# A graph-network kernel: TensorE's progress counted in larger units

## The chip, the cores and the metric

The kernel runs on one core of a Trainium2 chip. The metric is the device time of one execution in microseconds (us), median of several runs. TensorE does the matrix products, VectorE and ScalarE the elementwise work, GpSimd the gathers by index, SyncE the plain loads and stores.

## The reference

12500 nodes with 128 features, 200000 edges sorted by destination. Each edge brings the transformed features of its source node and an embedding of its type; a segment sum over the destinations makes the message of a node; a GRU cell and a layer norm follow.

```python
src_h = h[src] @ W_msg.T + b_msg
emb = edge_embed[jnp.clip(edge_type, 0, NUM_EDGE_TYPES)]
msg = src_h + emb
messages = jax.ops.segment_sum(msg, dst, num_segments=num_nodes)
h_new = _gru_cell(messages, h[:num_nodes], W_ih, W_hh, b_ih, b_hh)
x = _layernorm(x + h_new)
```

Destinations are dense at low node numbers (the destination is 12500 times the square of a uniform number), so the kernel treats the first 3328 nodes apart.

## The kernel before

**Sparse part.** 764 tiles of 128 edges, in 191 groups of G = 4. GpSimd gathers the source rows of each tile (`gather`, L587 to L593) into a ring of RING = 23 slots. VectorE makes one-hots of the destinations (L830) and types (L832), up to AHEAD = 3 groups ahead. TensorE multiplies: three bf16 parts per tile (L1051; plain f32 at L1047 for the first 22 groups), then four matmuls for the types (L1056). VectorE adds the group's sums to a ring of nodes (L877, item "GA").

**Dense part.** For the first 3328 nodes TensorE counts how often each source occurs. 1684 slots of 128 edges each (item "B") go through two one-hots, `ohk` (L848, L851) and `ohl` (L854), which VectorE makes for OB = 4 slots at once in a ring of KB = 12 slots; TensorE multiplies them into 3 PSUM banks of counts (L1069), with 108 columns per node, MOST = 4 nodes per bank. A window of nodes can need several slots; `pieces(e)` tells which banks a slot writes, and `BANK_LAST` the last slot of each of the 832 banks. ScalarE copies a finished bank (L1199). For each block of 128 nodes (26 blocks) 98 matmuls of 384 columns (L1083, item "F") multiply the counts of the block before with the resident features, VectorE adds three parts (L889, item "S"), TensorE turns the sum (L1094) and ScalarE copies it (L1208, L1209).

**GRU and layer norm.** 49 blocks of 256 nodes, in stages: TensorE L1012, L1026, L1029; VectorE L784 to L818; ScalarE L1176, L1179, L1184; SyncE loads and stores.

**Order.** `schedule()` writes one list, ITEMS, of all of this; every engine walks it in order and waits on counting semaphores. VectorE's one-hots of a slot group are issued right after the item two groups ahead of it in the list (the `ahead` table), behind whatever stands on its queue. What TensorE tells the others is: `s_used` (one per sparse tile; GpSimd waits for it before it reuses a ring slot, L589), `s_grp` (one per sparse group; VectorE waits for it at L829 and L873), `s_kd` (one per slot of counts; VectorE waits for it at L842 before it overwrites a ring slot, ScalarE at L1196 before it copies a bank).

Of the kernel before, what the change touches and what calls it, by code (L numbers as in the profile page):

```python
# [7 lines left out]
G = 4  # L8
# [21 lines left out]
OB = 4  # L30
KB = 3 * OB
# [18 lines left out]
AHEAD = 3  # L50
# [73 lines left out]
SLOTS_N = len(DS)  # L124
# [15 lines left out]

BANK_LAST = {b: e for e in range(SLOTS_N) for b, _, _, _ in pieces(e)}

def slot_table():
# [156 lines left out]
def gnn_kernel(nc, x, xT, xN, srcT, dstT, typT, dstG, dstC, dstS, dstB, rec, srcA, typA, dstE, low, table, masks,  # L302
               wmsg, bmsg, embT, wihT, whhT, bih, bhh, out):
    ctx = ExitStack()
    with ctx:
# [98 lines left out]
        def late(n):  # L404
# [27 lines left out]

        names = ("s_idx s_gl s_dt s_tl s_lb s_w s_io s_id s_d s_mg s_sg s_bg s_fl s_tab s_dc s_so "
                 "s_blk s_ptr s_z s_bad s_sum s_prm s_tm s_te s_cp s_si s_st "
                 "s_bi s_em s_cn s_used s_oh s_grp s_acc s_ok s_kd s_eb s_fd s_toh s_tr s_sl s_main "
                 "s_e18 s_wp s_wc s_xn s_hh s_pm s_rz s_t2 s_n s_y s_mv s_sd s_ln s_xc s_p1 s_xe s_p2 s_xl s_xw s_nid s_sc s_tt s_xt").split()
        S = {n: sem(n) for n in names}
        s_g = [sem(f"s_g{i}") for i in range(RING)]
# [184 lines left out]
        def _(v):  # L623
# [196 lines left out]
            with v.If(bad == 0):  # L820
                settle()
                regs = {}

                def prepare(it):
                    if it[0] == "G":
                        g = it[1]
                        b, w = g % AHEAD, WG[g]
                        if g >= AHEAD:
                            v.wait_ge(S["s_grp"], g - AHEAD + 1)  # L829
                        v.tensor_tensor(onehots(g)[0], rel[:, g, :].unsqueeze(2).to_broadcast([P, G, w]),  # L830
                                        count_up[:, 0:w].unsqueeze(1).to_broadcast([P, G, w]), ALU.is_equal)
                        v.tensor_tensor(tohb[:, b, 0:G * ND2].rearrange("p (g u t) -> p g u t", u=2, t=NT),  # L832
                                        typ[:, g * G:g * G + G].unsqueeze(2).unsqueeze(3).to_broadcast([P, G, 2, NT]),
                                        count_up[:, 0:NT].unsqueeze(1).unsqueeze(1).to_broadcast([P, G, 2, NT]),
                                        ALU.is_equal).then_inc(S["s_oh"], 1)
                    elif it[0] == "B":
                        a = it[1]
                        group = range(a, min(a + OB, SLOTS_N))
                        if a % (4 * P) == 0:
                            v.wait_ge(S["s_te"], 3 * (a // (4 * P) + 1))  # L840
                        if a >= KB:
                            v.wait_ge(S["s_kd"], a - KB + len(group))  # L842
                        k, m = len(group), max(DS[e][1] for e in group)

                        nodes = ohk[:, a % KB:a % KB + k, 0:m * HC].rearrange("p k (d c) -> p k d c", c=HC)
                        numbers = count_up[:, 0:m * HC].rearrange("p (d c) -> p d c", c=HC)

                        v.tensor_tensor(  # L848
                            nodes[:, :, :, HT:HC], numbers[:, :, HT:HC].unsqueeze(1).to_broadcast([P, k, m, HI]),
                            key[:, a:a + k, :].unsqueeze(2).to_broadcast([P, k, m * HI // 2, 2]), ALU.is_equal)  # L850
                        v.tensor_tensor(  # L851
                            nodes[:, :, :, 0:HT], numbers[:, :, HT:2 * HT].unsqueeze(1).to_broadcast([P, k, m, HT]),
                            sort[:, a:a + k].unsqueeze(2).unsqueeze(3).to_broadcast([P, k, m, HT]), ALU.is_equal)
                        v.tensor_tensor(  # L854
                            ohl[:, a % KB:a % KB + k, :].rearrange("p k (c t) -> p k c t", t=2),
                            count_up[:, 0:P].rearrange("p (c t) -> p c t", t=2).unsqueeze(1).to_broadcast([P, k, P // 2, 2]),
                            lo[:, a:a + k, :].unsqueeze(2).to_broadcast([P, k, P // 2, 2]),
                            ALU.is_equal).then_inc(S["s_ok"], 1)

                def load_bases(table, at, k, hi):  # L860
                    _, vals = nc.values_load_multi_w_load_instructions(
                        table[0:1, at:at + k], engines=[ET.DVE], min_val=0, max_val=hi,
                        skip_runtime_bounds_check_because="the least destination of a group is a node")
                    return vals

                def consume(it):
                    seen = BEFORE[it]
                    if it[0] == "GA":
                        g = it[1]
                        if g % 4 == 0:  # L870
                            for j, q in enumerate(load_bases(gbI, g, min(4, GROUPS - g), R - 1)):
                                regs[g + j] = q
                        v.wait_ge(S["s_grp"], g + 1)  # L873
                        if seen:
                            v.wait_ge(S["s_acc"], seen)
                        d = ring[:, :, bass.ds(regs[g], WG[g])]
                        v.tensor_tensor(d, d, g2[:, :, 0:WG[g]], ALU.add).then_inc(S["s_acc"], 1)  # L877
                    elif it[0] == "wrap":
                        v.wait_ge(S["s_acc"], seen)
                        m = ring[:, :, 0:W]  # L880
                        v.tensor_tensor(m, m, ring[:, :, R:R + W], ALU.add).then_inc(S["s_acc"], 1)
                        v.wait_ge(S["s_acc"], seen + 1)
                        v.memset(ring[:, :, R:R + W], 0.0).then_inc(S["s_acc"], 1)
                    elif it[0] == "S":
                        q = it[1]
                        v.wait_ge(S["s_fd"], q + 1)
                        if q:
                            v.wait_ge(S["s_tt"], q)
                        v.tensor_reduce(added[:, :], psf[:, 0:3 * H].rearrange("p (c f) -> p f c", c=3), AX, ALU.add  # L889
                                        ).then_inc(S["s_sc"], 1)  # L890
                    elif it[0] == "keys":
                        dense_keys(it[1])
                    elif it[0] == "weights":
                        weights()
                    elif it[0] in STAGES or it[0] == "zero":
                        final(*it, False, BEFORE[(it[0], it[1])] if it[0] == "cn" else seen)

                ahead = {}
                for kind, back in (("G", AHEAD - 1), ("B", KB // OB - 1)):
                    own = [it for it in ITEMS if it[0] == kind and (kind == "G" or it[1] % OB == 0)]  # L900
                    for a, it in enumerate(own):
                        if kind == "G":
                            ahead.setdefault(("GA", own[a - back][1]) if a >= back else None, []).append(it)
                        else:
                            ahead.setdefault(own[a - back] if a >= back else ("G", 0), []).append(it)
                for it in ahead[None]:
                    prepare(it)
                for it in ITEMS:
                    consume(it)
                    for nxt in ahead.get(it, []):  # L910
                        prepare(nxt)
# [36 lines left out]
        def _(pe):  # L948
# [84 lines left out]
            with pe.If(bad == 0):  # L1033
                pe.wait_ge(S["s_id"], 2)
                for it in ITEMS:
                    if it[0] == "G":
# [6 lines left out]
                        for j in range(G):  # L1043
# [5 lines left out]
                            else:  # L1049
                                for c in range(3):  # L1050
                                    ins = pe.matmul(g2[:, 0, 0:w], xg[:, p % RING, c * H:(c + 1) * H], oh16[:, j, :],  # L1051
                                                    start=(j == 0 and c == 0), stop=(j == G - 1 and c == 2),
                                                    skip_group_check=True)
                            ins.then_inc(S["s_used"], 1)
                        for j in range(G):
                            ins = pe.matmul(g2[:, 1, 0:w], tohb[:, g % AHEAD, j * ND2:j * ND2 + P], oh16[:, j, :], start=False,  # L1056
                                            stop=(j == G - 1), skip_group_check=True)
                        ins.then_inc(S["s_grp"], 1)
                    elif it[0] == "B":
                        e = it[1]  # L1060
                        _, _, k, tiles = DS[e]
# [4 lines left out]
                        for bank, held, d, m in pieces(e):  # L1066
                            if bank >= NB and held == 0 and k == 0:
# [1 line left out]
                            ins = pe.matmul(psb[:, bank % NB, held * HC:(held + m) * HC], ohl[:, e % KB, :],  # L1069
                                            ohk[:, e % KB, d * HC:(d + m) * HC], start=(k == 0), stop=(k == tiles - 1),  # L1070
                                            skip_group_check=True)
                        ins.then_inc(S["s_kd"], 1)
                    elif it[0] == "F":
                        _, q, f = it
                        if f == 0:
# [43 lines left out]
        def _(act):  # L1119
# [66 lines left out]
            with act.If(bad == 0):  # L1186
                for it in ITEMS:
                    if it[0] == "turn":
                        turned(it[1])
                    elif it[0] == "B":  # L1190
                        e = it[1]
                        for bank, _, _, _ in pieces(e):
                            if BANK_LAST[bank] != e:
                                continue
                            q, n = bank * MOST // FB, bank * MOST % FB
                            act.wait_ge(S["s_kd"], e + 1)  # L1196
                            if q >= 2 and n == 0:
                                act.wait_ge(S["s_fd"], q - 1)
                            act.copy(Bb[q % 2][:, :, n:n + MOST],  # L1199
                                     psb[:, bank % NB, 0:MOST * HC].rearrange("p (d h) -> p h d", h=HC)  # L1200
                                     ).then_inc(S["s_eb"], 1)
# [92 lines left out]
```

## Time and profile before

| | |
|---|---|
| median of 3 runs | 1033.03 us (1032.25 to 1034.47) |
| the profiled execution | 1032.54 us, span 1030.4 us |
| mean granted TensorE clock | 0.969 |
| TensorE matmul busy | 945.4 us (92%) |
| VectorE busy | 837.7 us (81%) |
| GpSimd busy | 761.5 us (74%) |
| ScalarE busy | 636.9 us (62%) |

Busy time counts an engine's instructions, not its waits, and says nothing of who waits for whom: for that one reads the view of waits, and the order of time at single places. A matmul's printed duration is longer than its step, since matmuls are pipelined; the distance from one start to the next is what it takes. Lines of several matmuls in a row are merged, with their count behind the x.

### The profile page before, as it was taken

To read this page: it belongs to the slowest core of one execution; us is meant where nothing else is said; L and a number is where in the kernel's file an instruction comes from. 1 tells how busy PE (TensorE), PEld (TensorE's weight loads), DVE (VectorE), ACT (ScalarE), POOL (GpSimd) and SP (SyncE) were. 2 spreads that over 40 slices of the span, in tenths; PEclk is the share of its full clock that TensorE was granted. 3 is DMA by queue.
4 is the path that set the end of the run, shared out by engine and by line. 5 is a ranking of instruction groups with operands and counts; after the bars stand their busy time and mean duration, and the time that the engine had idled before them with its cause. 6 is when DMAs were issued, how large, how long until landed. Compare 5 with 4: busy or idle time off the path is not lost.

```text
span 1030.4 us, 23001 instructions
## 1 busy us (share of the span) xinstructions
PE 945.4 (92%) x8241; PEld 626.6 (61%) x8241; DVE 837.7 (81%) x2672; ACT 636.9 (62%) x1215; POOL 761.5 (74%) x807
## 2 busy tenths in 40 slices
PE   5679899999999999999999999999999999899983
PEld 2247556666666666666666666666666666566651
DVE  8657698888888988888889888889887888798544
ACT  4664255666565766667667676666666766675532
POOL 7777777777777777777777777777777777777770
PEclk8985899999999999999999999999999999999997
DMA  8879223333343334333334334333343334343341
GB/s 259 240 212 348 52 65 91 96 94 97 93 112 91 100 95 111 96 95 101 104 94 112 94 96 109 96 98 109 94 111 95 104 102 110 94 111 102 101 121 36
DMA packets 95665, 116.97 MB, mean 114 GB/s; under 512 B 20027, under 2 KB 81271, under 8 KB 95544
## 3 DMA queue, kind: packets, MB, share of 16 engines
q0 software_dynamic: 36608, 75.94, 27.9%
q1 hardware_dynamic: 57080, 37.80, 12.3%
q10 hardware_dynamic: 1856, 1.68, 0.7%
q8 instruction: 68, 1.11, 0.5%
q14 instruction: 53, 0.43, 0.1%
HBM read 99.34 MB, written 16.00 MB: 112 GB/s over the span
## 4 chain that ended last, share of the span: by engine, by line
PE 68%; DVE 12%; issue 6%; ACT 5%; DMA 5%; POOL 3%; SPq 1%; DVEq 0%; ACTq 0%
PE psf L1083 30%; PE psb L1069 12%; PE pAB L1012 5%; PE pAB L1026 5%; PE psg L1051 5%; POOL xg L590 3%; PE psg L1047 3%; DVE ohk L848 2%; PE psg L1056 2%; DVE ohl L854 2%; PE pAB L1029 2%; ACT mem L1199 2%; DMA arena<-in_x 1%; DMA xg<-x_split,idx 1%; DVE ohk L851 1%
## 5 line engine op out<-in xcount | busy, mean ns | idle before, releaser
L590 POOL DMA_INDIRECT xg<-x_split,idx x676 | 643.7, 952 | 206.0 <-issue 175.9
L1083 PE MATMUL psf<-mem 128*128 128x384 bf16 x2548 | 563.3, 327 | 6.1 <-ACT arena L1209 5.3
L1199 ACT CAST mem<-psb 128x432 f16<-128x432 f32 x832 | 404.2, 521 | 224.2 <-PE psb L1069 220.0
L1069 PE MATMUL psb<-ohk,ohl 128*128 128x108 bf16 (+3 forms) x1801 | 386.0, 257 | 20.7 <-DVE ohl L854 13.0
L848 DVE TENSOR_TENSOR ohk<-table_bank,prm 128x392 bf16<-128x392 f16 (+3 forms) x421 | 259.8, 617 | 35.5 <-PE psb L1069 34.1
L1083 PEld LDWEIGHTS psf<-mem 128*128 128x128 f16 x2548 | 219.2, 98 | 105.2 <-issue 17.5
L1069 PEld LDWEIGHTS psb<-ohk,ohl 128*128 128x128 bf16 x1801 | 166.2, 99 | 143.8 <-DVE ohl L854 22.2
L854 DVE TENSOR_TENSOR ohl<-table_bank,prm 128x512 bf16<-128x512 f16 x421 | 173.7, 413 | 0.0
L590 POOL DMA_INDIRECT xg<-in_x,idx x88 | 84.6, 962 | 27.4 <-issue 21.0
L851 DVE TENSOR_TENSOR ohk<-table_bank,sort 128x40 bf16<-128x40 f16 (+3 forms) x421 | 102.1, 243 | 0.0
L877 DVE TENSOR_TENSOR mem<-mem,psg 128x120 f32 (+10 forms) x191 | 55.9, 293 | 54.1 <-PE psg L1056 52.6
L1051 PE MATMUL psg<-ohs,xg 128*128 128x56 bf16 (+9 forms) x2028 | 96.0, 195 | 4.3 <-issue 2.9
L1051 PEld LDWEIGHTS psg<-ohs,xg 128*128 128x128 bf16 x2028 | 86.2, 97 | 19.3 <-issue 3.5
L830 DVE TENSOR_TENSOR ohs<-rel,table_bank 128x240 f32<-128x240 f16 (+10 forms) x191 | 83.3, 436 | 0.8 <-DVE flag L738 0.8
L1012 PE MATMUL pAB<-whh,xb 128*128 128x384 f32 x188 | 69.4, 492 | 0.0
L1176 ACT ACTIVATE arena<-pAB 128x512 f32<-128x512 f32 x47 | 28.1, 597 | 60.8 <-PE pAB L1029 60.7
L1184 ACT ACT_TABLE_LOAD x48 | 61.6, 1283 | 0.8
L1176 ACT ACT_TABLE_LOAD x48 | 61.6, 1283 | 0.8
L1056 PE MATMUL psg<-ohs,tohb 128*128 128x60 bf16 (+10 forms) x764 | 56.6, 196 | 0.0
L1026 PE MATMUL pAB<-wihc,mem 128*128 128x384 f32 x140 | 51.8, 493 | 0.7 <-DVE cnts L770 0.7
L784 DVE TENSOR_TENSOR arena<-pAB,arena 128x256 f32<-128x256 f32 x47 | 19.8, 421 | 36.7 <-ACT arena L1176 36.6
L1029 PE MATMUL pAB<-emw,cnts 128*128 128x512 f32 x94 | 43.4, 543 | 0.0
(148 smaller groups left out, 797.0 us busy)
## 6 DMA issues: line engine op xcount, KB each, us to landing
xg<-x_split,idx POOLq DMA_INDIRECT x676
x_split<-mem SPq DMA_DIRECT2D x24, 384.0 KB
xb<-in_xT SPq DMA_DIRECT2D x49, 128.0 KB
arena<-in_x SPq DMA_DIRECT2D x24, 256.0 KB, 7.2
arena<-in_xN SPq DMA_DIRECT2D x47, 128.0 KB
out<-arena SPq DMA_DIRECT2D x18, 128.0 KB
out<-spill SPq DMA_DIRECT2D x17, 128.0 KB
out<-spill SPq DMA_DIRECT2D x112, 8.0 KB
```

What stands on the lines that cost most here:

```text
L590: pool.indirect_dma_start(out=xg[:, p % RING, :] if split else xg32(p % RING), out_offset=None, in_=x_d if split else x, in_offset=bass.In ...
L830: v.tensor_tensor(onehots(g)[0], rel[:, g, :].unsqueeze(2).to_broadcast([P, G, w]), count_up[:, 0:w].unsqueeze(1).to_broadcast([P, G, w]), ...
L848: v.tensor_tensor(nodes[:, :, :, HT:HC], numbers[:, :, HT:HC].unsqueeze(1).to_broadcast([P, k, m, HI]), key[:, a:a + k, :].unsqueeze(2).to ...
L851: v.tensor_tensor(nodes[:, :, :, 0:HT], numbers[:, :, HT:2 * HT].unsqueeze(1).to_broadcast([P, k, m, HT]), sort[:, a:a + k].unsqueeze(2).u ...
L854: v.tensor_tensor(ohl[:, a % KB:a % KB + k, :].rearrange("p k (c t) -> p k c t", t=2), count_up[:, 0:P].rearrange("p (c t) -> p c t", t=2) ...
L1012: ins = pe.matmul(pAB[:, s, H:4 * H], xb[:, i % 2, s * P:(s + 1) * P], whh[:, :], start=True, stop=False, skip_group_check=True)
L1026: pe.matmul(pAB[:, s, 0:3 * H], sums[:, s * P:(s + 1) * P], wihc[:, :], start=False, stop=False, skip_group_check=True)
L1051: ins = pe.matmul(g2[:, 0, 0:w], xg[:, p % RING, c * H:(c + 1) * H], oh16[:, j, :], start=(j == 0 and c == 0), stop=(j == G - 1 and c == 2 ...
L1069: ins = pe.matmul(psb[:, bank % NB, held * HC:(held + m) * HC], ohl[:, e % KB, :], ohk[:, e % KB, d * HC:(d + m) * HC], start=(k == 0), st ...
L1083: pe.matmul(psf[:, 0:3 * H], Bb[q % 2][0:kk, HT + h, :], xs[0:kk, h, :, :].rearrange("p c f -> p (c f)"), start=(h == 0), stop=(h == HI - ...
L1176: act.activation(rz[:, :, :], pAB[:, :, H:3 * H], ACT.Sigmoid).then_inc(S["s_rz"], 1)
L1199: act.copy(Bb[q % 2][:, :, n:n + MOST], psb[:, bank % NB, 0:MOST * HC].rearrange("p (d h) -> p h d", h=HC)).then_inc(S["s_eb"], 1)
```

## The change

`then_inc(S["s_kd"], 1)` stands only on slots in `TOLD`: the last slot of each bank, and a fourth slot in a row without one (880 of 1684). `TOLD_BY[e]` is the count that says that slot e is done. The signal of every sparse tile goes; the last matmul of a group adds G = 4 to `s_used`, which VectorE's waits on the group now use too, and `s_grp` is gone.

```diff
 BANK_LAST = {b: e for e in range(SLOTS_N) for b, _, _, _ in pieces(e)}
+
+
+def told_slots():
+    ends, told, since = set(BANK_LAST.values()), [], 0
+    for e in range(SLOTS_N):
+        since += 1
+        if e in ends or since == OB:
+            told.append(e)
+            since = 0
+    return told
+
+
+TOLD = frozenset(told_slots())
+TOLD_BY = [1 + sum(t < e for t in TOLD) for e in range(SLOTS_N)]
...
                         if g >= AHEAD:
-                            v.wait_ge(S["s_grp"], g - AHEAD + 1)
+                            v.wait_ge(S["s_used"], G * (g - AHEAD + 1))
...
                         if a >= KB:
-                            v.wait_ge(S["s_kd"], a - KB + len(group))
+                            v.wait_ge(S["s_kd"], TOLD_BY[a - KB + len(group) - 1])
...
-                        v.wait_ge(S["s_grp"], g + 1)
+                        v.wait_ge(S["s_used"], G * (g + 1))
...
-                            ins.then_inc(S["s_used"], 1)
                         for j in range(G):
                             ins = pe.matmul(g2[:, 1, 0:w], tohb[:, g % AHEAD, j * ND2:j * ND2 + P], oh16[:, j, :], start=False,
                                             stop=(j == G - 1), skip_group_check=True)
-                        ins.then_inc(S["s_grp"], 1)
+                        ins.then_inc(S["s_used"], G)
...
-                        ins.then_inc(S["s_kd"], 1)
+                        if e in TOLD:
+                            ins.then_inc(S["s_kd"], 1)
...
-                            act.wait_ge(S["s_kd"], e + 1)
+                            act.wait_ge(S["s_kd"], TOLD_BY[e])
```

## Rows read from the trace of the kernel before

**Rows 1.** The page: busy time of each engine, and the chain that ended last.
```profile
PE 945.4 (92%) x8241; PEld 626.6 (61%) x8241; DVE 837.7 (81%) x2672; ACT 636.9 (62%) x1215; POOL 761.5 (74%) x807
...
PE 68%; DVE 12%; issue 6%; ACT 5%; DMA 5%; POOL 3%; SPq 1%; DVEq 0%; ACTq 0%
```

**Rows 2.** The view of waits, GpSimd's gathers: total us, times, longest us.
```profile
POOL xg L590 <- issue: 196.9, 646, 0.3
POOL xg L590 <- PE psg L1051: 29.6, 97, 0.3
```

**Rows 3.** Order of time, GpSimd, the last gather: start, us, what [idle before].
```profile
1004.69 0.94 POOL L590 DMA_INDIRECT xg<-x_split,idx  x1 [0.30 <-issue]
```

**Rows 4.** Order of time, TensorE, the last sparse group.
```profile
1009.32 0.65 PE L1051 MATMUL psg<-ohs,xg 128*128 128x88 bf16 x12
```

**Rows 5.** Order of time, two fourth tiles: their gathers and the groups that use them.
```profile
200.41 0.95 POOL L590 DMA_INDIRECT xg<-x_split,idx  x1 [0.30 <-issue]
...
204.43 0.25 PE L1051 MATMUL psg<-ohs,xg 128*128 128x56 bf16 x3 [0.64 <-DMA xg<-x_split,idx]
...
647.38 0.94 POOL L590 DMA_INDIRECT xg<-x_split,idx  x1 [0.30 <-issue]
...
649.79 0.60 PE L1051 MATMUL psg<-ohs,xg 128*128 128x76 bf16 x12
```

**Rows 6.** Order of time, TensorE: steps with and without signals.
```profile
158.19 0.54 PE L1069 MATMUL psb<-ohk,ohl 128*128 128x108 bf16 x8
...
158.57 1.52 PE L1012 MATMUL pAB<-whh,xb 128*128 128x384 f32 x4
...
400.02 0.26 PE L1069 MATMUL psb<-ohk,ohl 128*128 128x216 bf16 x1
400.11 0.49 PE L1083 MATMUL psf<-mem 128*128 128x384 bf16 x2
400.43 0.52 PE L1051 MATMUL psg<-ohs,xg 128*128 128x64 bf16 x12
400.79 0.28 PE L1056 MATMUL psg<-ohs,tohb 128*128 128x64 bf16 x4
```

**Rows 7.** One line's view: the matmuls of the count slots.
```profile
L1069 PE MATMUL psb<-ohk,ohl x1801: 208/255/479, 83.5 to 965.4; 128*128 128x108 bf16 x92, 128*128 128x216 bf16 x47, 128*128 128x432 bf16 x30, 128*128 128x324 bf16 x12
```

**Rows 8.** Order of time, 158 to 169 us: TensorE's slots and VectorE's one-hots.
```profile
160.42 0.34 DVE L848 TENSOR_TENSOR ohk<-table_bank,prm 128x392 bf16<-128x392 f16 x1
...
161.91 0.26 DVE L877 TENSOR_TENSOR mem<-mem,psg 128x104 f32 x1 [0.71 <-PE psg L1056]
...
162.38 0.22 DVE L832 TENSOR_TENSOR tohb<-typ,table_bank 128x72 bf16<-128x72 f16 x1
...
163.81 0.26 PE L1069 MATMUL psb<-ohk,ohl 128*128 128x108 bf16 x2
...
164.10 0.36 DVE L848 TENSOR_TENSOR ohk<-table_bank,prm 128x392 bf16<-128x392 f16 x1 [1.49 <-PE psb L1069]
...
167.43 0.35 DVE L848 TENSOR_TENSOR ohk<-table_bank,prm 128x392 bf16<-128x392 f16 x1
...
167.81 0.41 DVE L854 TENSOR_TENSOR ohl<-table_bank,prm 128x512 bf16<-128x512 f16 x1
...
168.46 0.21 PE L1069 MATMUL psb<-ohk,ohl 128*128 128x108 bf16 x1
```

**Rows 9.** The view of waits: 160-600 us, 600-965 us, and (VectorE) whole span.
```profile
PE psb L1069 <- DVE ohl L854: 4.7, 7, 0.9
PEld psb L1069 <- DVE ohl L854: 10.4, 18, 1.3
...
PE psb L1069 <- DVE ohl L854: 2.2, 3, 1.0
PEld psb L1069 <- DVE ohl L854: 3.6, 5, 1.1
...
DVE ohk L848 <- PE psb L1069: 34.1, 37, 1.7
```

More of the change, by code:

```diff
@@ L434, in gnn_kernel @@
                  "s_blk s_ptr s_z s_bad s_sum s_prm s_tm s_te s_cp s_si s_st "
-                 "s_bi s_em s_cn s_used s_oh s_grp s_acc s_ok s_kd s_eb s_fd s_toh s_tr s_sl s_main "
+                 "s_bi s_em s_cn s_used s_oh s_acc s_ok s_kd s_eb s_fd s_toh s_tr s_sl s_main "
                  "s_e18 s_wp s_wc s_xn s_hh s_pm s_rz s_t2 s_n s_y s_mv s_sd s_ln s_xc s_p1 s_xe s_p2 s_xl s_xw s_nid s_sc s_tt s_xt").split()
```

## Prediction

> **What bounds the kernel now.** I read the page first, then who waited for whom, then the order of time at three places. On the page TensorE is busy 92% of the span and makes 68% of the chain that ended last, VectorE 12%, GpSimd 3% [rows 1]. Read alone, that says "TensorE is the bound, so cheapen TensorE". The second look is at GpSimd, which is called only 74% busy. Its gathers take 0.94 us each [rows 3], and the idle time before every one of them is 0.3 us, never more, whether the profile calls the releaser "issue" or TensorE [rows 2]. That makes a gather every 1.24 to 1.25 us, and 764 of them 950 us. So GpSimd runs at its own fixed pace from the first gather to the last one at 1004.69 [rows 3]; the ring of 23 slots never holds it back. The last group of sparse tiles starts on TensorE at 1009.32 [rows 4], 4.63 us after the last gather was issued. Another group shows how near that is to the floor: its fourth tile was issued at 200.41, and TensorE, after 9 of 12 matmuls, waited 0.64 us for the DMA and went on at 204.43, so 4.02 us from issue to use where the landing bound [rows 5]. The fourth tile of the last group is used some 0.3 us after 1009.32 (nine of twelve matmuls, which take 0.36 us in rows 6), so 4.9 us after its issue. TensorE as it runs now has 4.9 - 4.02 = 0.9 us in hand before the gathers bind, or 2.2 us by the shortest way from issue to use that I found, 2.73 us (fourth tile issued at 647.38, TensorE's group starts at 649.79, plus 0.3 us) [rows 5]. Both TensorE and GpSimd are therefore within some 2 us of setting the end.
>
> **Part 1: the signals that go.** Before, every slot of counts signals (1684) and every sparse tile (764) and every group (191). After, 880 slots signal (832 that end a count bank, and 48 at the fourth slot without one; both counted from the code) and 191 groups. So 804 + 764 = 1568 signals are removed, on matmuls that stay. What is one worth on TensorE? Eight slots of 108 columns, each signalling, start at 158.19 and the next matmul starts at 158.57: 47.5 ns each, where 108 columns at 2.4 GHz are 45 ns. A signalling slot of 216 columns takes 0.09 us from its start to the next start (400.02 to 400.11), again its 90 ns of columns; two matmuls of 384 columns that signal nothing take 0.32 us (400.11 to 400.43), also their columns. In a sparse group twelve matmuls with four signals take 0.36 us (400.43 to 400.79), 30 ns each [rows 6]. Beyond the columns (64 of them are 26.7 ns) there are 0 to 3 ns per matmul, whether each, every third or none signals. The ends are 0 and 2.5 ns per signal, at most 1568 x 2.5 ns = 3.9 us; I take 0, since more signals per matmul show no longer step.
>
> The Trainium skill, page TensorE: Matmul & The Clock Gate, section "The cost: per-tile semaphore tail", says that increments of consecutive matmuls serialize at 26.3 ns each. By that page 1568 signals would be some 41 us of TensorE's time, which is an estimate from its figure; the 47.5 ns above, which has room for 2.5 ns, does not show it in the issue rate.
>
> **Part 2: the waits that keep their instant.** ScalarE's evacuations wait for a slot that ends a bank, and each of these still signals at once. VectorE's preparation of a sparse group and its add waited for the group's last matmul and still do. Nothing is added or removed on these queues. Cost 0; no bound is needed beyond the 0.01 us resolution of the rows.
>
> **Part 3: GpSimd's wait.** Gather p waits for tile p - 23. That tile is now told with its group, at worst 9 + 4 matmuls of such a group later, 0.4 us at 30 ns each [rows 6]. It costs nothing as long as the ring has slack: 23 gathers at 1.25 us are 28.8 us from a slot's gather to its next, of which 3 to 5 lie between issue and use at the places above and the rest is cover; and rows 2 show no wait over 0.3 us. If that cover were gone, each us would count in full, since gathers set the floor.
>
> **Part 4: VectorE's wait for slots of counts.** This is the edit with a price. VectorE makes one-hots for four slots at a time and waits until the fourth slot of the group three back is read (ring of 12). By the code that fourth slot signals itself in 203 of 418 groups; in 62, 38 and 115 the next signal comes 1, 2 and 3 slots later. Slots last from 83.5 to 965.4, 0.52 us each on average [rows 7], so a release comes up to 1.6 us later, and more where TensorE does a GRU stage in between. Behind the waiting instruction on VectorE's queue stand the one-hots and adds of the sparse groups, the GRU's elementwise steps and the next one-hots. The cover is the stock: 8 slots ready (4.2 us) before, 5 to 8 after. Where VectorE has idle time it recovers; where TensorE already waits for one-hots it has no stock left.
>
> One place worked through [rows 8], in block 1. One-hots of slots 184 to 187 were made at 160.42, released by slot 175 (the second before the sparse group). Slot 175 signals no more; the next that does is 178, one of the two at 163.81, done about 164.06. Before it TensorE has a sparse group and a GRU stage. So one-hots of 0.79 us (as long as those from 167.43 to 167.81 + 0.41) move behind 164.06, and with them the add and one-hots of the sparse group that ran from 161.91 to 162.38 + 0.22, 0.69 us. The one-hots of slots 188 to 191, which started at 164.10, now start at about 164.06 + 0.79 + 0.69 = 165.5, 1.4 us later. VectorE is then busy without a gap until those of slots 192 to 195, at 167.43, ready at 168.22. They become ready at about 169.6; TensorE wants slot 192 at 168.46 (counting slots from 163.81). It waits 1.0 to 1.2 us that it did not wait before, the lower value if VectorE's small idle pieces give back 0.2. The same pattern (count windows of several tiles on few nodes, a sparse group and a GRU stage ahead of the release) recurs in the first half.
>
> How often: from 160 to 600 us TensorE and its weight loads waited 7 + 18 = 25 times for one-hots (15.1 us), from 600 to 965 3 + 5 = 8 times (5.8 us); VectorE waited for slots 37 times in all, 34.1 us [rows 9]. A block of counts lasts 882/26 = 34 us, so the first stretch has 13 blocks. Low end: only the worked place, 1 us, and the rest recovered. High end: one such run in each of 13 blocks at half of 1.1 us, 7 us, and 8 x 0.1 us in the second stretch, where windows are wide and most release slots end a bank: 8 us. A late TensorE stays late, for VectorE's and ScalarE's chains shift with it, and the last group has 0.9 us or more in hand before the gathers would take over [rows 3 to 5]. Some of it falls where TensorE already waits for ScalarE's evacuation or for the reduction (L889). I take 4.5 us, the middle of 1 and 8. **Sum:** 0 + 0 + 0 + 4.5, on the execution of 1032.54 us (span 1030.4) that gives 1037.0; the same on the median of 1033.03 is 1037.5.
>
> **Rivals.** Tests here tell about 0.2%, or 2.1 us, from no change.
> (A) VectorE's late releases cost net 2.1 us or more, up to 10: 1035.1 to 1043, centre 1037.5. For it: rows 8 and 9. Against: VectorE waits 34.1 us for slots, so it is often ahead of TensorE, and lateness there costs nothing [rows 9].
> (B) The cover holds, slower by less than 2.1 us or nothing: about 1033.5. For it: half of the releases do not move, and TensorE starts a slot group with stock in most blocks. It decides if fewer than four of the 13 blocks behave as block 1.
>
> **Numbers.** A 0.56, B 0.36, C beyond 2.1 us 0.08 (it must be real and use all of the 2.2 us; the rest of C lies within B's 0.36). The forecast is A's centre, 1037.5. The range takes in B whole and C's end, and A up to 10 us: 1030.8 to 1043.0; some 0.07 lies above and 0.06 below. Faster 0.08, same 0.36, slower 0.56.
>
> **What the profile after would show.** Part 1 right: eight consecutive 108-column slots still 47 ns apart, and twelve matmuls of a sparse group still 0.36 us; wrong: steps shorter by some ns and PE's wait times grow instead. Part 3: idle before gathers still 0.3 us, last gather still near 1004.7; wrong: longer waits on TensorE there. Part 4 right: VectorE's wait for slots grows from 34 us towards 50 or more, TensorE's waits for one-hots grow from 20.9 us by some 5 to 8 us, mostly before 600 us, the last slot (965.4) and the last sparse group (1009.3) move later by about 4.5 us; in block 1 the one-hots of slot 184 start at about 164. The prediction is wrong if these waits grow and the last slot still comes at 965, which would mean that lateness is absorbed, or if a fixed gap of any engine (0.30 us of GpSimd) shrinks with fewer signals on the chip.

## The result, and the profile after

| | before | after |
|---|---|---|
| median, us | 1033.16 (10 runs) | 1045.07 (9 runs) |
| ratio, 95% interval | | 1.0107 (1.0091 to 1.0124) |
| profiled execution, span | 1032.54, 1030.4 | 1043.44, 1041.3 |
| TensorE matmul busy | 945.4 | 950.0 |
| VectorE busy | 837.7 | 839.6 |

The change makes the kernel slower by 1.1%, 11.9 us by the medians and 10.9 us by the spans of the profiled executions. The work is the same (TensorE has 8241 matmuls before and after); what grew is waiting. TensorE's busy time is 4.6 us longer all the same, probably because a matmul's printed duration is longer than its step, so that each new gap uncovers a printed end. The view of one line, TensorE's matmuls of the count slots, in the kernel after (here L1082; durations in ns, then first and last start in us; under it what ended the idle time before them, and who waited for them):

```profile
L1082 PE MATMUL psb<-ohk,ohl x1801: 208/255/545, 82.0 to 978.2; 128*128 128x108 bf16 x92, 128*128 128x216 bf16 x47, 128*128 128x432 bf16 x30, 128*128 128x324 bf16 x12
its engine sat idle before it (us, times) until:
  DVE ohl L868: 59.3, 86
  ACT mem L1213: 27.0, 59
  issue: 19.5, 57
who waited for it (us, times):
  ACT mem L1213: 213.6, 244
  DVE ohk L862: 71.5, 58
```

The line before is in [rows 7]: last slot at 965.4, now at 978.2, 12.8 us later. VectorE's wait for slots went from 34.1 us, 37 times [rows 9], to 71.5 us, 58 times. TensorE's idle time before these matmuls until one-hots came went from 35.2 to 59.3 us, and until ScalarE's copies of banks from 21.9 to 27.0 us. These sums count a wait twice where both the weight load and its matmul stood idle, so they grow by more than the delay. The matmuls' own waits, from 160 to 970 us, before and then after:

```profile
PE psb L1069 <- DVE ohl L854: 6.8, 10, 1.0
PE psb L1069 <- ACT mem L1199: 6.5, 11, 1.3
...
PE psb L1082 <- DVE ohl L868: 15.5, 28, 1.0
PE psb L1082 <- ACT mem L1213: 8.9, 15, 1.3
```

That is 8.7 us more for one-hots and 2.4 us more for bank copies.

Block 1, worked through in the prediction, looks as follows after the change. Order of time, all engines; the stretch runs 0.4 us earlier in this execution than in that of [rows 8]:

```profile
163.40 0.26 PE L1082 MATMUL psb<-ohk,ohl 128*128 128x108 bf16 x2
...
163.65 0.36 DVE L862 TENSOR_TENSOR ohk<-table_bank,prm 128x392 bf16<-128x392 f16 x1 [3.57 <-PE psb L1082]
...
164.36 0.25 DVE L891 TENSOR_TENSOR mem<-mem,psg 128x104 f32 x1
...
164.97 0.36 DVE L862 TENSOR_TENSOR ohk<-table_bank,prm 128x392 bf16<-128x392 f16 x1
...
166.58 0.42 ACT L1193 ACTIVATE arena<-arena 128x256 f32<-128x256 f32 x1 [2.73 <-DVE arena L799]
...
168.29 0.35 DVE L862 TENSOR_TENSOR ohk<-table_bank,prm 128x392 bf16<-128x392 f16 x1
...
168.67 0.41 DVE L868 TENSOR_TENSOR ohl<-table_bank,prm 128x512 bf16<-128x512 f16 x1
...
169.14 0.10 PEld L1082 LDWEIGHTS psb<-ohk,ohl 128*128 128x128 bf16 x1 [1.32 <-DVE ohl L868]
```

The reader is to see three things. VectorE sat idle for 3.57 us before the one-hots of slots 184 to 187, which before had no wait. The add and one-hots of the sparse group (164.36) and the next one-hots (164.97) queue behind. And the weight load of slot 192 waits 1.32 us where it had not waited. In steps, the slot starts 5.74 us after the pair at 163.40; before, it started 4.65 us after the pair at 163.81 [rows 8]. So TensorE lost 1.09 us here.

GpSimd and the sparse part show no change. From the waits and the order of time, after:

```profile
POOL xg L604 <- issue: 217.6, 714, 0.3
POOL xg L604 <- PE psg L1069: 14.9, 49, 0.3
...
1004.01 0.95 POOL L604 DMA_INDIRECT xg<-x_split,idx  x1 [0.30 <-issue]
...
1020.53 0.65 PE L1065 MATMUL psg<-ohs,xg 128*128 128x88 bf16 x12
```

Still never more than 0.3 us before a gather and the last one at 1004.01 (before 1004.69 [rows 3]), but the last sparse group starts at 1020.53, not 1009.32 [rows 4]: TensorE is now behind the gathers by 16.5 us.

Where the delay builds up is seen from the nine type matmuls that end a block of counts, at five blocks. After:

```profile
155.61 0.67 PE L1102 MATMUL psf<-mem,sel 128*128 128x128 f16 x9
...
358.63 0.67 PE L1102 MATMUL psf<-mem,sel 128*128 128x128 f16 x9
...
625.14 0.67 PE L1102 MATMUL psf<-mem,sel 128*128 128x128 f16 x9
...
831.69 0.67 PE L1102 MATMUL psf<-mem,sel 128*128 128x128 f16 x9
...
978.73 0.67 PE L1102 MATMUL psf<-mem,sel 128*128 128x128 f16 x9
```

Before, the same five stood at 156.01, 352.93, 615.58, 819.97 and 965.94. The delay is -0.4, 5.7, 9.6, 11.7 and 12.8 us: 10 us by 615, which is 0.7 us for each of 14 blocks, and another 3.2 us after. The 14 are not alike: the first loses 1.25 us, three more lose 1.2 to 1.5 us, one loses nothing and one gives 0.3 us back. Hardly any of the delay is given back before 966: it falls by 0.6 us in all from 578 to 681, and later by no more than 0.2 us at a time.

In the last 40 us 1.6 us return, and those are the clock. From the group at 994.37 to the last one TensorE took 14.95 us before and 13.37 us after (1007.16 to 1020.53). In both, TensorE stood idle for 2.86 us after the first of these groups. Before, the granted clock then fell from 1.00 (2.4 GHz) to a mean of 0.81 from 994 to 1003, so part of that stretch ran at the lower level (1.2 GHz): the next group, its types and four matmuls of a GRU stage took 3.59 us, and 2.00 us after the change, where the clock stayed at 1.00.

### The profile page after: what moved, and what is told of

Its sections match the earlier page's. It is cut to its first block, busy times and chain, and to the rows that moved or that the text cites. A ratio compares the mean times of both kernels' runs of the same rounds, so it can differ in the third digit from the quotient of the medians.

```text
span 1041.3 us, 23001 instructions
## 1 busy us (share of the span) xinstructions
PE 950.0 (91%) x8241; PEld 624.8 (60%) x8241; DVE 839.6 (81%) x2672; ACT 634.4 (61%) x1215; POOL 761.2 (73%) x807
## 4 chain that ended last, share of the span: by engine, by line
PE 66%; DVE 18%; issue 5%; ACT 5%; DMA 4%; SPq 1%; POOL 1%; DVEq 0%; ACTq 0%
PE psf L1097 28%; PE psb L1082 12%; PE pAB L1026 6%; PE pAB L1040 6%; PE psg L1065 5%; DVE ohk L862 4%; DVE ohl L868 3%; DMA arena<-in_x 3%; PE pAB L1043 2%; PE psg L1069 2%; DVE ohk L865 2%; PE psg L1061 2%; DVE ohs L844 1%; ACT mem L1213 1%; DVE arena L798 1%
## 5 line engine op out<-in xcount | busy, mean ns | idle before, releaser
L1082 PE MATMUL psb<-ohk,ohl 128*128 128x108 bf16 (+3 forms) x1801 | 387.7, 259 | 31.1 <-DVE ohl L868 21.1
L862 DVE TENSOR_TENSOR ohk<-table_bank,prm 128x392 bf16<-128x392 f16 (+3 forms) x421 | 260.3, 618 | 74.0 <-PE psb L1082 71.5
L1082 PEld LDWEIGHTS psb<-ohk,ohl 128*128 128x128 bf16 x1801 | 165.5, 99 | 161.4 <-DVE ohl L868 38.2
L891 DVE TENSOR_TENSOR mem<-mem,psg 128x120 f32 (+10 forms) x191 | 55.8, 292 | 39.8 <-PE psg L1069 35.8
L1193 ACT ACTIVATE arena<-arena 128x256 f32<-128x256 f32 x47 | 19.6, 417 | 51.5 <-DVE arena L799 50.8
```

Of the source, the lines that this page charges most:

```text
L862: v.tensor_tensor(nodes[:, :, :, HT:HC], numbers[:, :, HT:HC].unsqueeze(1).to_broadcast([P, k, m, HI]), key[:, a:a + k, :].unsqueeze(2).to ...
```

## The experiments

Two theories stood at the start. **Late releases:** VectorE's wait for a slot that is told later is the whole loss. **Signals or the sparse part:** telling less often itself does something, on TensorE, on GpSimd or in VectorE's sparse work. Ratios are to the kernel before on the same chip, where its medians were 1032.61 (the first four kernels below), 1034.36 (the next four) and 1035.38 us (the last four). The expectations give times on the scale of 1033 us, so the ratio is what to hold them against; it rests on all executions and can differ from the quotient of two medians by up to 0.0008.

### Each part alone

```diff
# e1_counts_only: of the change only
+                            v.wait_ge(S["s_kd"], TOLD_BY[a - KB + len(group) - 1])
...
+                        if e in TOLD:
+                            ins.then_inc(S["s_kd"], 1)
...
+                            act.wait_ge(S["s_kd"], TOLD_BY[e])
# e2_sparse_only: of the change only
-                            ins.then_inc(S["s_used"], 1)
...
-                        ins.then_inc(S["s_grp"], 1)
+                        ins.then_inc(S["s_used"], G)
```

> Only the count slots' part of the change: 804 fewer signals there, waits counted in told slots; every sparse tile still signals. Late releases (VectorE's one-hots wait for a slot up to 3 later): all of the loss, 1044 to 1046 us. If instead the sparse part costs something (GpSimd or VectorE told later), this stays within 3 us of before, about 1033 to 1036.

> Only the sparse part of the change: one signal of 4 per group in place of five. Late releases: nothing here, 1033 us, within 0.2% of before, idle before gathers still 0.3 us. If the sparse part carries the loss: 1040 us or more. If signals cost TensorE time: faster, down to the floor of the gathers at 1031.

Counts only: 1045.12 us, 1.0116 (1.0095 to 1.0137). Sparse only: 1032.96 us, 1.0001 (0.9992 to 1.0009). The loss is in the counts' part, and the sparse part costs and gains nothing that can be told.

### The wait moved without its signals, and the signals gone without moving a wait

```diff
# e3_wait_moved: the kernel before, but
-                            v.wait_ge(S["s_kd"], a - KB + len(group))
+                            v.wait_ge(S["s_kd"], LATER[a - KB + len(group) - 1] + 1)
# e4_release_told: the changed kernel, but
-        if e in ends or since == OB:
+        if e in ends or e % OB == OB - 1:
```

`LATER[e]` is the slot at which the changed kernel would tell slot e.

> All signals kept as before; only VectorE's wait before its one-hots is moved to the slot at which the changed kernel would tell it (0 to 3 slots later). Late releases: the same loss as the whole change, 1044 to 1046 us, with the full number of signals on TensorE. If fewer signals themselves do something (for or against), this differs from the changed kernel by that: fewer signals worth 2 us or more would put this at 1047 or above.

> The changed kernel, but the slots that VectorE waits for (every fourth) signal too, beside those that end a bank; fewer signals than before, no release moved. Late releases: the loss is gone, 1033 us, and not faster. If fewer signals gain anything, it shows here alone: below 1031.

Wait moved, all 1684 signals kept: 1045.23 us, 1.0126 (1.0107 to 1.0145). Fewer signals (1051 + 191, so 1397 are gone), no release moved: 1033.37 us, 1.0005 (0.9995 to 1.0015). In the second the idle times before the count matmuls are those of before:

```profile
  DVE ohl L868: 35.6, 45
  ACT mem L1213: 21.9, 51
```

The loss follows the wait and not the number of signals. The second kernel alone could not show a gain of more than the 2 us that the gathers leave. The first can: there TensorE is some 17 us behind the gathers, and with 1568 signals more than the changed kernel it has a ratio of 1.0126 against 1.0107, no difference clear of the two intervals.

### 3900 more signals

```diff
# e5_more_signals: the kernel before, but
+                                    if c < 2:
+                                        ins.then_inc(S["s_more"], 1)
                             ins.then_inc(S["s_used"], 1)
...
-                                      start=(h == 0), stop=(h == HI - 1), skip_group_check=True)
+                                      start=(h == 0), stop=(h == HI - 1), skip_group_check=True
+                                      ).then_inc(S["s_most"], 1)
```

> The kernel before with 3900 more signals on TensorE that nobody waits for: on the first two of the three matmuls of each split sparse tile (1352) and on each of the 2548 matmuls of 384 columns. Signals are free on TensorE: 1033 us, steps as before (30 ns in a sparse group, 0.32 to 0.33 us for two matmuls of 384 columns). If a signal costs 2.5 ns (the bound in the prediction): 9.8 us more, 1043. By the figure of 26.3 ns on the page TensorE: Matmul & The Clock Gate of the Trainium skill it would be some 100 us more, an estimate.

1033.08 us, 0.9994 (0.9983 to 1.0005). Order of time, TensorE, with a signal on every one of these matmuls of 384 columns and on all twelve of the group:

```profile
399.78 0.49 PE L1085 MATMUL psf<-mem 128*128 128x384 bf16 x2
400.10 0.52 PE L1051 MATMUL psg<-ohs,xg 128*128 128x64 bf16 x12
400.46 0.28 PE L1058 MATMUL psg<-ohs,tohb 128*128 128x64 bf16 x4
```

0.32 us and 0.36 us, as in [rows 6] with none and with four. A signal on a matmul in a running sequence costs TensorE nothing that can be seen; the upper end of the ratio, 0.05%, is 0.5 us over 3900 signals, 0.13 ns each if none of it hid in TensorE's waits. The prediction cited a tail model from the Trainium skill, page TensorE: Matmul & The Clock Gate, section "The cost: per-tile semaphore tail". That section speaks of the tail behind a batch of tiles packed into the array; the prediction stretched it to matmuls one after another, and it does not carry over to the throughput of this kernel.

### Is GpSimd the floor?

```diff
# e12_light_dense: the kernel before, but (leaves most of the dense product out)
+                            n = 3 if h in (0, HI - 1) else 1
-                            pe.matmul(psf[:, 0:3 * H], Bb[q % 2][0:kk, HT + h, :],
+                            pe.matmul(psf[:, 0:n * H], Bb[q % 2][0:kk, HT + h, :],
...
```

> The kernel before with most of the dense product left out: all but the first and last of the 98 matmuls of a block multiply 128 columns in place of 384, some 270 us less work on TensorE. Gathers at 1.25 us each are the floor: 1029 to 1032 us, last gather still near 1004. If TensorE is the bound: under 1000 us, with the gathers closer together or started earlier.

1032.36 us, 0.9986 (0.9977 to 0.9995). The page, its first part:

```profile
PE 784.8 (76%) x8241; PEld 568.5 (55%) x8241; DVE 837.4 (81%) x2672; ACT 616.0 (60%) x1215; POOL 761.2 (74%) x807
```

And its waits and last gather:

```profile
PE psg L1051 <- DMA xg<-x_split,idx: 92.0, 99, 2.9
...
1004.04 1.02 POOL L590 DMA_INDIRECT xg<-x_split,idx  x1 [0.30 <-issue]
```

TensorE has 160 us less of busy time (784.8 for 945.4, at a mean granted clock of 0.91 in place of 0.97; the 270 us that were expected were too many), and the kernel gains 0.14%. Of the freed time 92 us went into waiting for gathers, whose pace stayed 1.25 us. The floor is real: the kernel before stands on it within 1.4 us, and an engine that the page calls 74% busy sets it.

The gathers are not all that stands in that queue. The 764 of them at 1.25 us make 955 us, but the first starts at 7.34 and the last at 1004.69, 997 us. Most of the rest is 28 other indirect loads (`prm` and `mem`, L600 and L606), which run at the same pace from 12.50 to 49.93 us, after the fourth gather. They are part of the floor too.

### A deeper ring of one-hots

```diff
# e7_deep_before: the kernel before; e6_deep_after: the changed kernel
-RING = 23
+RING = 17
-KB = 3 * OB
+KB = 4 * OB
# e13_deep_same_place: e6_deep_after, and in the order of VectorE's work
-                for kind, back in (("G", AHEAD - 1), ("B", KB // OB - 1)):
+                for kind, back in (("G", AHEAD - 1), ("B", 2)):
```

> The kernel before with the same rings (16 and 17). VectorE's stock grows beyond what it was, TensorE's waits for one-hots (35 us) shrink. Gathers are the floor: gain of 0.5 to 2.5 us at most, 1030.5 to 1032.5. If they are no floor: the 20 us of these waits from 160 to 965 us come back in good part, 1015 to 1025.

> The changed kernel with the one-hot ring of count slots 16 deep in place of 12 (and the gather ring 17 deep in place of 23, to make room). Late releases eat the stock: with four more slots the stock is 9 to 12 again and the loss goes, 1032 to 1035 us. If the loss came from anything but the stock of one-hots, it stays at 1044. If the shorter gather ring binds, idle times over 0.3 us appear before gathers.

The kernel before with it: 1034.33 us, 0.9994 (0.9983 to 1.0006). Its idle time for one-hots fell from 35.2 to 4.3 us and nothing came of it, since TensorE's waits for gathers from 160 to 970 us rose from 1.3 to 7.6 us. That is the floor again, and here a later one: the shorter gather ring did bind, early and mostly once. GpSimd's waits before gathers,

```profile
POOL xg L590 <- PE psg L1047: 10.9, 23, 4.2
```

had 4.2 us in one piece, at 69.8 us, and the last gather came at 1007.35 in place of 1004.69. (With the changed kernel the longest such wait was 0.7 us in `e6_deep_after`, last gather 1004.11, and 2.8 us in `e13_deep_same_place`, last gather 1007.37.)

The changed kernel with it: 1037.44 us, 1.0034 (1.0021 to 1.0048). Two thirds of the loss are gone, but the expected 1032 to 1035 was missed. The view of the count matmuls says what is left:

```profile
  ACT mem L1213: 39.8, 69
  issue: 23.1, 70
  DVE ohl L868: 3.9, 12
...
  DVE ohk L862: 65.3, 52
```

Waits for one-hots are gone (3.9 us), and waits for ScalarE's bank copies have grown to 39.8 us, from 21.9 before the change and 22.6 in the kernel before with the same rings. VectorE is still blocked for 65.3 us. This suggests a second path. What stands behind the blocked wait on VectorE's queue is not one-hots alone, it is the GRU's steps; ScalarE's tanh (L1193) waits for these, and behind it, on ScalarE's queue, stand the copies that free TensorE's banks. ScalarE's wait for L799 (L785 in the kernel before) fits that: 34.2 us before the change, 50.8 after, 45.1 here. The last kernel keeps the deeper ring and puts VectorE's one-hots back to the place in its queue where they stood with 12 slots:

> The changed kernel with the rings 16 and 17 deep, but VectorE's one-hots stay at the place in its queue that they had with 12 slots, so the wait there is for a slot four earlier, told at least one slot sooner than before the change. If the 3.5 us that the deeper ring left are VectorE blocked in its in-order queue, with GRU steps and through them ScalarE's bank copies behind it: gone, 1032 to 1034 us, VectorE's wait for slots far under 34 us. If they come from the shorter gather ring or from fewer signals: 1037 still.

1034.80 us, 1.0000 (0.9989 to 1.0011). The same view, and ScalarE's wait:

```profile
  DVE ohl L868: 33.9, 45
  issue: 16.2, 57
  ACT mem L1213: 13.1, 42
...
  DVE ohk L862: 5.5, 7
...
ACT arena L1193 <- DVE arena L799: 25.4, 36, 1.9
```

VectorE's blocked time is 5.5 us, the waits for bank copies are 13.1 us, and all of the loss is gone, with the coarse signals in place. These two kernels differ in nothing but that place (and the slot that the wait there names), so the residue of 3.4 per thousand was the blocked queue, not the short gather ring nor the fewer signals. That it reached TensorE over ScalarE rests on the waits: no kernel here cut that way alone. The most telling waits are those of `e10_one_later` below.

### How much lateness costs how much

```diff
# e9_first_half: e1_counts_only, but
-        if e in ends or since == OB:
+        if e in ends or since == OB or e >= SLOTS_N // 2:
# e10_one_later and e11_three_later: the kernel before, but (1, 3)
-                            v.wait_ge(S["s_kd"], a - KB + len(group))
+                            v.wait_ge(S["s_kd"], a - KB + len(group) + 1)
```

> Count slots told coarsely only up to slot 841 (near 480 us), every slot after it signals. The loss is about 1 us per block of 34 us where windows need two or three slots: two thirds of it, 1040 to 1042 us, and the last sparse groups 8 to 9 us later. If the loss were spread evenly: half, 1038.

> All signals as before; every wait of VectorE before its one-hots is one slot later (418 slots of lateness in sum; the change had 62 + 2 x 38 + 3 x 115 = 483). If the sum of lateness sets the loss: 1042 to 1043 us. If only long delays break the stock (my worked place needed 3.6 us): under 1036.

> The same with every wait three slots later (1254 slots in sum). Sum of lateness: 30 us more, 1060 to 1065. If the 115 releases that the change moved by three were the ones that matter: little above the changed kernel, 1045 to 1050.

First half only: 1041.68 us, 1.0063 (1.0047 to 1.0078), 6.5 us. That is 59% of the full change's loss of 10.7 per thousand, nearer to two thirds than to half, though the interval holds both. Its trace is clearer: from the first block's type matmuls to those at 484 (before) TensorE falls behind by 8.5 us, as in the changed kernel, and then by only 0.4 us more up to 966. By the code 318 of the 483 slots of lateness, 66%, lie in that half. One slot later everywhere: 1045.05 us, 1.0092 (1.0076 to 1.0107), 9.5 us, as the sum of lateness said. But it is lost in another way than in the change. The matmuls' own waits, 160 to 970 us:

```profile
PE psb L1069 <- ACT mem L1199: 11.7, 16, 1.6
...
PE psb L1069 <- DVE ohl L854: 7.6, 12, 1.0
```

Waits for one-hots have hardly grown (6.8 before), and those for ScalarE's bank copies have grown from 6.5 to 11.7 us, with ScalarE's own wait for L785 at 45.2 us, from 34.2. Nothing but the slot of VectorE's wait differs from the kernel before, so a late release can reach TensorE by the second path nearly alone. (This profiled execution, 1037.74 us, is the fastest of its six; in a median one these waits are probably longer.) Three slots later: 1118.21 us, 1.0801 (1.0783 to 1.0819), 83 us where that rule said 30. The rule of the sum holds for small lateness and fails upward: per slot of lateness 9.5/418 = 0.023 us, the change 11/483 = 0.023 us, three later 83/1254 = 0.066 us. Since the first two lose their time in different waits, their equal price may be chance. In the last case TensorE falls so far behind that the gather ring fills too:

```profile
POOL xg L590 <- PE psg L1051: 103.3, 110, 5.4
```

The start differs from one execution to the next: over all kernels here the first count slot starts between 79.0 and 83.5 us and the first block's type matmuls between 153.0 and 157.8. Absolute times of single profiles are comparable only to that; the ratios rest on several executions each.

## Why the prediction was right or wrong

**Signals (part 1): right.** Taken at 0, and 3900 more cost nothing (e5_more_signals), about a twentieth of the prediction's bound of 2.5 ns at the upper end of the interval. Fewer of them gained nothing either (e4_release_told), but there the gathers would have capped a gain.

**Waits that keep their instant, and GpSimd's wait (parts 2 and 3): right.** The sparse part alone is 1.0001, and the gathers' pace and longest idle time did not move with it.

**The floor: right.** With 0.9 to 2.2 us in hand, taking 160 us of work off TensorE gained 0.14%, 1.4 us. One reading behind it was loose: 764 gathers do not fill the time up to 1004.69 by themselves, 28 other indirect loads of GpSimd do their part.

**The mechanism of part 4: right, in its place and its order of size.** The worked place in block 1 said one-hots at about 164 and 1.0 to 1.2 us of new wait; the trace has 163.65 and a loss of 1.09 us.

**The size of part 4: wrong.** The term "I take 4.5 us, the middle of 1 and 8" measured 11 to 12 us at the end and 12.8 us at the last slot. Two steps of it failed, and taking the middle had no ground of its own: the low end of 1 us needed everything but the worked place to recover, and next to nothing did.

First, the count: "one such run in each of 13 blocks at half of 1.1 us". The delay grew by 10.0 us from 156 to 616 us, 0.71 us per block, where half of 1.1 is 0.55; and "8 x 0.1 us in the second stretch" was 3.2 us. Together that is 13.2 us where the high end had 8. Block 1 was no rare case: with three others it lost 1.2 us or more.

Second, the discount: "Some of it falls where TensorE already waits for ScalarE's evacuation". The opposite happened. These waits grew, from 21.9 to 27.0 us (the matmuls' own from 6.5 to 8.9). The likely cause, by the waits of this kernel and of e10_one_later, is that the same blocked queue reaches TensorE by a second way, over the GRU steps and ScalarE. The prediction listed the GRU's steps as queued behind the wait and did not go on to ask who waits for them; that is the step that was left out. The deeper ring took away the waits for one-hots and about two thirds of the loss; the third that was left, 1.0034 of 1.0107, went with the blocked queue. That is no split of the changed kernel's own loss, since its waits differ from those with the deeper ring: its matmuls' own waits grew by 8.7 us for one-hots and 2.4 us for bank copies, and how the loss divides between the two ways stays open.

"A late TensorE stays late" was right and speaks against the discount that stood next to it: on its way from 156 to 966 us the delay never shrank by more than 0.6 us. With it, the sum at its own high end was 8 us, and the range's upper end of 1043.0 lay below the measured 1045.07. The waits for one-hots grew from 20.9 us by 24.8 us from 160 to 970 (15.5 + 30.2), not by 5 to 8; both figures add weight loads to matmuls and so count part of it twice, and the matmuls alone went from 6.8 to 15.5 us.

**Rivals.** B (cover holds) fell, though narrowly by its own count: it needed fewer than four of 13 blocks to behave as block 1, and four, block 1 among them, lost 1.2 us or more; but most of the others were not free either, and the 14 lose 0.71 us each on average. C fell with its premise, since the steps are the same with signals and without. D was not tested apart; the sparse part, where it would arise, costs nothing either way (e2_sparse_only).

## What to carry to other kernels

A coarser signal saves the engine that sends it nothing that could be measured here, and it can be dear for the one that waits: what counts is not how many signals are sent but whether the exact instruction that someone's wait names still sends one. Here a signal at every fourth slot, where the one-hots' waits stand, leaves 1397 of 2639 signals out at no cost. When a wait moves later on an in-order queue, follow everything behind it to its own waiters, two engines far, and do not discount delays of an engine like TensorE here (92% busy), which gave back no more than 0.6 us of 12.8 while the count slots ran.

GpSimd, at a constant pace with a small constant gap before each gather, was the floor here at 74% busy. Such a pace is worth finding before anything else: it told what a gain on another engine could be worth. To confirm it, take work off the busiest engine and see whether the time follows.

## What was not expected of the hardware

The time of the kernel follows lateness of a release more than linearly: 1 slot 0.9%, 3 slots 8.0%, with a stock of 8 slots.

GpSimd's gather of 128 rows takes 0.94 to 0.95 us (its median; single ones up to 1.5 us) and 0.30 us more to the next, whether TensorE signals per tile or per group, and also with TensorE at 76% busy. From 160 us to the last gather that makes 1.26 us each on average, in the kernel before, in the changed one, with the light dense product and with a ring of 17.
